# GLA block with int8 feed-forwards on eight cores: weight splitting and the order of the opening rounds

### What is the reference?

```python
def ffn(x):                      # layer norm first; both operands rounded to int8 levels
    ls, rs = absmax(x, row) / 127, absmax(rhs, column) / 127
    return (round(x / ls) @ round(rhs / rs)) * ls * rs

x = x + 0.5 * ffn(layernorm(x))
n = layernorm(x)                                   # 16384 x 1024
q, k, v = n @ Wq, n @ Wk, n @ Wv                   # 512, 512, 1024 wide; 16 heads
gk = log_sigmoid(n @ Wgk1 @ Wgk2 + bgk2) / 16
for t in rows:                                     # per head
    h = h * exp(gk[t]) + k[t] (x) v[t]
    o[t] = (q[t] * scale) @ h
o = o * rsqrt(mean(o * o) + eps) * gnw * silu(n @ Wg)
x = x + o @ Wo
x = x + 0.5 * ffn(layernorm(x))
```

### What does the change do?

The high parts of Wk go to ScalarE (`act_wkh`). GpSimd drains between the pieces of the low parts of Wv and Wk, and only there. V of the first tile is computed for both halves of the columns in turn, high by high and low by high first, then the second tile is turned, and the products with the low weights come last (`pe_v_first`). VectorE's order in the opening follows that. In the short rounds keys are turned (`pe_tk`, `dve_kt`) ahead of the second tile's next normed rows (`pe_u`, `dve_u`), and ScalarE copies the last half of V ahead of the statistics of the next round.

```diff
--- before.py
+++ after.py
@@ -176,7 +176,7 @@
     chunks8 = [(c,) for c in range(8)]
 
     A_ROUND = (0, 1, 2, 4, 6)
-    for nm in ("a_wvh", "g_wvl", "g_wkh", "g_wk", "v_wfm"):
+    for nm in ("a_wvh", "g_wvl", "a_wkh", "g_wk", "v_wfm"):
         signal(nm, chunks8)
     signal("t_wft", chunks8)
     signal("v_wft", chunks8)
@@ -366,8 +366,6 @@
             if x is UTL and h == 0:
                 e.wait_ge(*(at("v_ul", r, il) if r <= NP else (d_utl[il], 16 * (r - NP))))
             for dt in range(8):
-                if (r, il, h) == (0, 0, 0) and n < 16:
-                    e.wait_ge(*at("g_wvl" if lo else "a_wvh", dt))
                 c = lo * 8 * D + dt * D + h * 512
                 ins = e.matmul(ps, x[:, dt * 256 + il * 128:dt * 256 + (il + 1) * 128], WV[:, c:c + 512],
                                start=(n == 0), stop=(n == 23))
@@ -376,6 +374,25 @@
                     if k == n:
                         other()
         done(ins, "t_v", r, il, h)
+
+    def pe_v_first(e):
+
+        ps = [unit(e, "v", 0, 0, h) for h in range(2)]
+        e.wait_ge(*at("a_uh", 0, 0))
+        for k, (x, lo) in enumerate(((UTH, 0), (UTL, 0), (UTH, 1))):
+            if k == 1:
+                e.wait_ge(*at("v_ul", 0, 0))
+            for h in range(2):
+                for dt in range(8):
+                    if h == 0 and k != 1:
+                        e.wait_ge(*at("g_wvl" if lo else "a_wvh", dt))
+                    c = lo * 8 * D + dt * D + h * 512
+                    ins = e.matmul(ps[h], x[:, dt * 256:dt * 256 + 128], WV[:, c:c + 512],
+                                   start=(k + dt == 0), stop=(k == 2 and dt == 7))
+                if k == 2:
+                    done(ins, "t_v", 0, 0, h)
+            if k == 1:
+                pe_u(e, 0, 1)
 
     def pe_z(e, r):
         if r > NP:
@@ -581,10 +598,8 @@
         pe_busy(e, 24)
         pe_u(e, 0, 0)
         for r in range(NP):
-            pe_v(e, r, 0, 0)
             if r == 0:
-                pe_u(e, 0, 1)
-                pe_v(e, r, 0, 1)
+                pe_v_first(e)
                 pe_z(e, r)
                 pe_v(e, r, 1, 0)
                 pe_gk(e, r)
@@ -594,6 +609,7 @@
                 pe_qk(e, "k", WK, r, 0)
                 pe_f1(e, r + 1, 1)
             else:
+                pe_v(e, r, 0, 0)
                 pe_z(e, r)
                 pe_v(e, r, 0, 1)
                 pe_gk(e, r)
@@ -605,9 +621,9 @@
                 pe_qk(e, "k", WK, r, 0)
             pe_u(e, r + 1, 0)
             pe_qk(e, "k", WK, r, 1)
-            pe_u(e, r + 1, 1)
             for il in range(2):
                 pe_tk(e, r, il)
+            pe_u(e, r + 1, 1)
             for il in range(2):
                 pe_s(e, r, il)
         for r in range(NP, NR):
@@ -985,8 +1001,9 @@
         e.wait_ge(*at("a_abc"))
         dve_apply(e, 0, 0)
         dve_u(e, 0, 0)
-        dve_apply(e, 0, 1)
+        dve_f1(e, 0, 1)
         dve_ul(e, 0, 0)
+        dve_x2(e, 0, 1)
         dve_u(e, 0, 1)
         dve_ul(e, 0, 1)
         for r in range(NP):
@@ -1002,10 +1019,10 @@
             if r == 0:
                 dve_kt(e, r, 0)
             dve_apply(e, r + 1, 1)
-            dve_u(e, r + 1, 1)
             if r > 0:
                 dve_kt(e, r, 0)
             dve_kt(e, r, 1)
+            dve_u(e, r + 1, 1)
             for il in range(2):
                 dve_ul(e, r + 1, il)
         dve_h(e, NP - 1, 1)
@@ -1195,6 +1212,10 @@
         e.wait_ge(d_wv[c], 16)
         done(e.copy(WV[:, c * D:(c + 1) * D], WVS[c]), "a_wvh", c)
 
+    def act_wkh(e, c):
+        e.wait_ge(d_wk[c // 4], 16 * 4)
+        done(e.copy(WK[:, c * KD:(c + 1) * KD], WKS[c]), "a_wkh", c)
+
     def act_setup(e):
         for il in range(2):
             x_load(e, 0, il)
@@ -1248,19 +1269,24 @@
         act_setup(e)
         act_istd2(e, 0, 0)
         act_uh(e, 0, 0)
+        for c in range(6):
+            act_wkh(e, c)
         act_istd2(e, 0, 1)
         for r in range(NP):
-            act_v(e, r, 0, 0)
             if r == 0:
                 act_uh(e, 0, 1)
+                for c in range(6, 8):
+                    act_wkh(e, c)
+                act_v(e, r, 0, 0)
                 act_v(e, r, 0, 1)
                 act_z(e, r)
+                act_istd(e, r + 1)
                 act_v(e, r, 1, 0)
-                act_istd(e, r + 1)
                 act_log(e, r)
                 act_uq(e, r + 1, 0)
                 act_v(e, r, 1, 1)
             else:
+                act_v(e, r, 0, 0)
                 act_z(e, r)
                 act_istd(e, r + 1)
                 act_v(e, r, 0, 1)
@@ -1269,9 +1295,9 @@
                 act_v(e, r, 1, 0)
             act_uq(e, r + 1, 1)
             act_decay(e, r)
-            act_istd2(e, r + 1, 0)
             if r > 0:
                 act_v(e, r, 1, 1)
+            act_istd2(e, r + 1, 0)
             act_istd2(e, r + 1, 1)
             act_uh(e, r + 1, 0)
             for il in range(2):
@@ -1328,6 +1354,13 @@
 
         return [slice(i, i + 256) for i in range(0, n, 256)]
 
+    def apart(e, n):
+
+        for i in range(0, n, 256):
+            if i > 0:
+                e.drain()
+            yield slice(i, i + 256)
+
     def gpsimd_body(e):
         e.iota(ST[:, 1:2].bitcast(I32), [[0, 1]], channel_multiplier=1)
         e.iota(DG[:, 0:128].bitcast(I32), [[1, 128]], channel_multiplier=0)
@@ -1335,18 +1368,17 @@
         for c in range(8):
             e.wait_ge(*at("a_wvh", c))
             hi, lo = WV[:, c * D:(c + 1) * D], WV[:, (8 + c) * D:(9 + c) * D]
-            for p in pieces(D):
+            if c > 0:
+                e.drain()
+            for p in apart(e, D):
                 ins = e.tensor_tensor(lo[:, p], WVS[c][:, p], hi[:, p], ALU.subtract)
             done(ins, "g_wvl", c)
         for c in range(8):
-            e.wait_ge(d_wk[c // 4], 16 * 4)
-            for p in pieces(KD):
-                ins = e.tensor_copy(WK[:, c * KD:(c + 1) * KD][:, p], WKS[c][:, p])
-            done(ins, "g_wkh", c)
-        for c in range(8):
-            e.wait_ge(*at("g_wkh", c))
+            e.wait_ge(*at("a_wkh", c))
             hi, lo = WK[:, c * KD:(c + 1) * KD], WK[:, (8 + c) * KD:(9 + c) * KD]
-            for p in pieces(KD):
+            if c > 0:
+                e.drain()
+            for p in apart(e, KD):
                 ins = e.tensor_tensor(lo[:, p], WKS[c][:, p], hi[:, p], ALU.subtract)
             done(ins, "g_wk", c)
         e.wait_ge(*at("g_wk", 7))
```

### What did one profiled run look like?

The page is one execution under the profiler, slowest core; times in us unless marked ns, Lnnn a source line. Parts: engine busy times, 40 slices in busy tenths (PEclk is TensorE's granted clock), DMA queues, the critical chain, the costliest instruction groups (busy, mean ns, idle before and its releaser), DMA issues.

```text
span 1146.6 us, 22049 instructions; the slowest of 8 cores (1138.6 to 1146.6 us)
## 1 busy us (share of the span) xinstructions
PE 1078.6 (94%) x8499; PEld 698.8 (61%) x8572; DVE 662.0 (58%) x1082; ACT 322.4 (28%) x568; POOL 191.1 (17%) x334
## 2 busy tenths in 40 slices
PE   4778989999999999999899999999999999999997
PEld 3335555668668667757757847847858744444443
DVE  6866656635555555465464474474431467666667
ACT  4721313122432442442441441441441420000000
POOL 0698888810000000000000000000000000000000
PEclk9988989999999999999999999999999999999999
DMA  8614333312212312212222122041036323444442
GB/s 265 169 58 127 111 128 112 129 38 74 57 37 75 57 38 75 38 56 75 33 52 69 25 75 65 23 81 47 2 74 195 101 65 101 129 131 127 144 131 92
DMA packets 89334, 99.79 MB, mean 87 GB/s; under 512 B 66192, under 2 KB 66192, under 8 KB 89232
## 3 DMA queue, kind: packets, MB, share of 16 engines
q1 hardware_dynamic: 67824, 78.46, 24.5%
q0 software_dynamic: 4224, 14.68, 4.0%
q10 hardware_dynamic: 17184, 5.25, 2.4%
HBM read 53.81 MB, written 29.36 MB: 73 GB/s over the span
## 4 chain that ended last, share of the span: by engine, by line
PE 84%; DVE 6%; DMA 3%; issue 2%; DVEq 2%; ACT 2%; POOL 1%; ACTq 0%; SPq 0%; POOLq 0%
PE PS L372 18%; PE PS L419 17%; PE PS L435 15%; PE PS L554 14%; PE PS L345 6%; PE PS L575 4%; DMA UTH<-BC 2%; PE PS L403 2%; PE PS L484 1%; PE PS L503 1%; PE PS L524 1%; PE PS L535 1%; PE PS L448 1%; DVE BC L858 1%; PE PS L511 1%
## 5 line engine op out<-in xcount | busy, mean ns | idle before, releaser
L372 PE MATMUL PS<-WV,UTH 128*128 128x512 bf16 x682 | 162.3, 387 | 16.7 <-DMA UTH<-BC 10.4
L554 PE MATMUL PS<-WV,WQ 128*128 128x512 bf16 x752 | 167.1, 379 | 1.1 <-issue 0.3
L554 PEld LDWEIGHTS PS<-WV,WQ 128*128 128x128 bf16 x768 | 74.9, 98 | 90.7 <-issue 0.7
L435 PE MATMUL PS<-UTH,WG 128*128 128x256 bf16 x1024 | 129.2, 273 | 0.0
L372 PEld LDWEIGHTS PS<-WV,UTH 128*128 128x128 bf16 x704 | 67.0, 99 | 99.6 <-issue 28.6
L1406 POOL TENSOR_SCALAR HBD<-HS,PAR 128x256 f32<-128x256 f32 x32 | 17.9, 572 | 652.8 <-PE PS L511 534.4
L435 PEld LDWEIGHTS PS<-UTH,WG 128*128 128x128 bf16 x1024 | 97.5, 98 | 18.7 <-issue 5.9
L419 PE MATMUL PS<-UTH,WK 128*128 128x256 bf16 x704 | 88.5, 274 | 0.0
L372 PE MATMUL PS<-WV,UTL 128*128 128x512 bf16 x339 | 84.7, 387 | 0.7
L345 PE MATMUL PS<-WF,UQT 128*128 128x512 bf16 x305 | 72.0, 388 | 9.8 <-ACT VS L1106 5.2
L419 PEld LDWEIGHTS PS<-UTH,WK 128*128 128x128 bf16 x704 | 69.4, 99 | 12.3 <-issue 0.6
(11 more groups left out here) (199 smaller groups left out, 1624.7 us busy)
## 6 DMA issues: line engine op xcount, KB each, us to landing
XS<-x SPq DMA_DIRECT2D x20, 512.0 KB, 4.3
x2s<-XS SPq DMA_DIRECT2D x16, 512.0 KB, 3.3
os<-OFS SPq DMA_DIRECT2D x16, 512.0 KB, 2.9
WQ<-os SPq DMA_DIRECT2D x16, 512.0 KB, 6.0
WK<-x2s SPq DMA_DIRECT2D x16, 512.0 KB, 4.8
y<-WK SPq DMA_DIRECT2D x15, 512.0 KB, 2.6
WG<-wf SPq DMA_DIRECT2D x8, 512.0 KB, 14.6
WQ<-wv SPq DMA_DIRECT2D x4, 512.0 KB, 18.6
```

Source lines behind the costliest of these rows:

```text
L372: ins = e.matmul(ps, x[:, dt * 256 + il * 128:dt * 256 + (il + 1) * 128], WV[:, c:c + 512], start=(n == 0), stop=(n == 23))
L435: ins = e.matmul(ps[:, m * 256:(m + 1) * 256], WG[:, c:c + 128], x[:, dt * 256:(dt + 1) * 256], start=(n == 0), stop=(n == 23))
L554: ins = e.matmul(ps, OT[t % 4][:, b:b + 128], WV[:, c:c + 512], start=(n == 0), stop=(n == 23))
```

### What were the times without the change?

| what | value |
|---|---|
| median of 3 runs (lowest to highest) | 1228.94 us (1143.89 to 1283.97) |
| profiled execution: time / span | 1148.13 us / 1146.6 us |
| TensorE busy | 1078.6 us (94%) |
| VectorE, ScalarE, GpSimd busy | 58%, 28%, 17% |
| TensorE busy, granted clock at 54 to 68 us | 9.48 of 14 us, 0.76 |
| the same at 68 to 83 us | 14.88 of 15 us, 1.00 |
| the same at 83 to 93 us | 5.17 of 10 us, 0.83 |
| the same at 93 to 121 us | 23.44 of 28 us, 0.94 |
| the same at 121 to 174 us | 48.52 of 53 us, 0.94 |
| the same at 174 to 221 us | 44.61 of 47 us, 1.00 |
| the same from 221 us | 900.33 of 926 us, 0.99 |

### What did the forecast say?

TensorE, busy 94%, was taken as the bound, with only its idle time and lowered clock in the opening rounds winnable: 10 + 3.5 + 0.5 - 1 = 13 us off 1143.9 and 1148.1 us, giving 1132 us, range 1124 to 1142.

### What happened to the run time?

The kernel now needs 0.91% less time.

| | before | after |
|---|---|---|
| undisturbed runs | 1143.89 and 1144.72 us | 1133.42 to 1134.51 us |
| ratio, 95% interval | | 0.9909 [0.9885, 0.9932] |
| span of the profiled execution | 1146.6 us | 1133.0 us |
| TensorE busy | 1078.6 us (94%) | 1076.5 us (95%) |
| GpSimd busy | 191.1 us | 186.4 us |

The changed kernel takes 1133.73 us (median of four runs), 10.6 us less than the 1144.3 us before. In some executions of any of these kernels the cores of a die are granted a lower clock and the time is longer; the ratio leaves such disturbed runs out, of before those of 1228.94 and 1283.97 us. The profiled execution of before took 1148.13 us, some 4 us more than the two runs in the table, so the spans of the two traces lie 13.6 us apart.

The account below looks back on a forecast made before the run.

Parts of the forecast that it names:

- drains should let VectorE in, another 5.5 us: Opening: drains between GpSimd's pieces let VectorE's long subtraction (6.32 us, its twin 0.75) in, so VectorE gains another 5.5 us.
- If a drain cost as much again: Slower case: 48 drains at 0.63 us each end Wk's low parts near 105 us, the kernel near 1153 us; chance 0.03.
- Opening: 10 us: Opening: VectorE gains 9 to 10 us and TensorE follows, through less waiting and fewer half-clock matmuls; 10 us gained.
- the 2.6 and 4.8 us forecast: Opening: TensorE's waits for Wv's last low part (2.6 us) and VectorE's rounded rows (4.8 us) go.
- the 2 to 3 us forecast for matmuls at half clock: Opening: half-clock matmuls around TensorE's two removed waits give another 2 to 3 us.
- The turn should come about 4 us earlier: Opening: with the low products last, the second tile's turn needs no GpSimd result and comes about 4 us earlier.
- The copy goes ahead, 2.5 us and perhaps 1 us of clock: Second short round: copying V before ScalarE's statistic gains 2.5 us, limited by a bank VectorE empties, and perhaps 1 us of clock.
- Turning keys first loses 1 us: Three rounds: VectorE's product falls between the last key matmul and the turn, losing 0.3 us each, 1 us.
- the copy's 3.5 us: Second short round: the sum's 3.5 us term for the copy of V going ahead in ScalarE's queue.

### Why the time came near the forecast and the parts did not

**The main cause.** Before the change VectorE's first subtraction of the next round was kept out for 6.2 to 8.9 us on every core, until GpSimd had finished the low parts of Wk, and TensorE then waited 3.9 to 7.5 us for the rounded rows (the next round's rows at int8 levels). The change removed that: the subtraction took 0.75 us, the opening (from the first matmul of V to the first feed-forward of the next round) 26.3 us in place of 37.5, and the time fell by 10.6 us, from 1144.3 to 1133.7 us (ratio 0.9909, 0.9885 to 0.9932). Putting Wk's high parts on ScalarE in the kernel before, and nothing else, already brought a ratio of 0.9929 and an opening of 31.3 us, with GpSimd's low parts ending 5.5 us earlier. It is sufficient for most of the gain, not necessary: with those casts back on GpSimd and the rest of the change kept, the ratio was 0.9869.

**The step that failed: "drains should let VectorE in, another 5.5 us."** The 5.5 us did not hang on the drains. Without them, and with the rest of the change, the subtraction took 0.78 to 1.17 us in the middle of undrained pieces and the ratio was 0.9896 for 0.9909. With V in its old order the drains even cost: 0.9953 with them, 0.9919 without, since TensorE waited 3.14 and 2.67 us for the slower low parts of Wv. The prediction took the drains for the remedy because pieces ran back to back beside the long subtraction. To the move of Wk's high parts to ScalarE it gave no term at all, and this move, the only part tried alone, brought most of the gain by itself. Where the subtraction met drained pieces it did get in (0.75 to 1.26 us); whether drains alone would have been enough in the kernel before was not tried.

**"If a drain cost as much again."** The prediction named this as the way to become slower, at 0.63 us for each of 48 drains. It did not happen: GpSimd's low parts, counted from their first piece, ended after 44.9 us with the 46 drains and after 37.7 us without them (medians of eight cores), 0.16 us for each.

**"Opening: 10 us."** Right in size: -11.2 us up to the feed-forward and +0.7 behind it (medians of eight cores). On the two profiled cores TensorE's idle time in the opening fell by 7.1 us, near the 2.6 and 4.8 us forecast; the 2 to 3 us forecast for matmuls at half clock came out at 4.4, as its busy time fell from 29.46 to 25.03 us while the granted clock rose from 0.86 to 1.00. The give-back was not in the sum. The wait for the keys behind the opening stayed at some 4 us, because it hangs on VectorE's chain of scan, sum, statistics and product, which starts with TensorE's own result, comes earlier with it and keeps its length: from the first feed-forward to the end of that wait it took 14.4 us before and 14.6 after on the profiled cores. But the eight matmuls behind that wait now took 3.5 us in place of 2.9 (medians), and the new order of the turns added some 0.5 us.

**"The turn should come about 4 us earlier."** Right: with the low products last the turn came 2.8 us earlier, 3.9 us counted from V's first matmul, and VectorE started 3.5 us earlier. In the time it was worth little: without drains the old order of V had an opening 3.8 us longer (29.4 for 25.6) and a ratio of 0.9919 for 0.9896, whose intervals overlap, because the stretch behind, with a shorter wait for the keys and on most cores the full clock after it, gave 3.7 us back.

**"The copy goes ahead, 2.5 us and perhaps 1 us of clock."** Mis-sized; it was worth nothing that can be measured. With the copy alone in its old place the ratio was 0.9908 and the second short round took 50.9 us for 50.6. With the old place TensorE waited 2.3 to 3.5 us for ScalarE, with the new one 2.1 to 3.1 us for VectorE, which empties the bank that the keys need. The prediction named that bank, and then priced the gain from one core's rows: the round was 3.1 us shorter on the profiled cores, 1.9 on the median core, and the run shows that little of this is the copy's. It went with the clock: with Wk's high parts alone moved, and the copy where it was, TensorE waited 2.6 to 3.8 us for it and the round still took 49.9 us for 52.5, at a full granted clock (1.00) on five cores, where before it was 0.94 or 0.97 on all.

**"Turning keys first loses 1 us."** A little more than forecast. From the last key matmul's end to the next round's V it took 3.58 us in each round before, and 1.5 us more over the three rounds after (medians of eight cores, 12.3 for 10.7): TensorE now waits 0.94 us for VectorE's product in each round. That order was not tried by itself.

**The time.** The prediction counted from 1143.9 and 1148.1 us and forecast 13 us less, 1132 us, with a change within 2% at 0.91. The runs gave 1133.7 us, 0.9% less; the 13 us were 2.4 too many. That the sum came so near is in part luck: the drains' 5.5 us came without the drains, the copy's 3.5 us did not come, and the 1.9 us that the second short round gained went with a higher clock and not with the copy.

**What stays open.** Why VectorE was kept out in some kernels and let in in others. With Wk's high parts alone moved, it came 7.21 us after the start of the low parts and was kept out to their end (3.44 us); with V in the old order, no drains and the rest of the change it came 7.21 us after the start of the same undrained pieces too, and took 0.91 us, while on two other cores of that kernel, where it came later, it was kept out to the end (1.73 and 1.77 us). Why the clock fell behind some waits and not behind others of the same length is open as well. The new order of V alone, and the drains alone, on the kernel before were not tried.

### What carries over to other kernels?

Before breaking up a burst on the engine that holds another one out, see when the burst ends and what can be taken off it: 5.5 us less work ahead of it did most of what three remedies did together. Price a removed wait by the next thing the waiting unit needs, here a bank that VectorE empties, and on the median core, not on one core's rows. And follow the displaced work: what GpSimd does while VectorE scans was worth 1.1 to 1.3 us in the scan. With that, the stretch behind the opening became 3.8 us shorter at a full clock on seven cores; how much of the rest is owed to the shorter scan was not taken apart.

### What did the runs show of the hardware?

VectorE's subtraction can be kept out to the end of a row of back-to-back GpSimd instructions, and not for one of them only: on all eight cores of before it ended 0.5 us after the row's end, having stood there for 8 pieces or more of 0.63 us. The Trainium skill ("SBUF — State Buffer", Who interferes with whom) says that the two engines share a port pair, that a `tensor_scalar` can enter a mode that uses it, and that whichever issues first has the pair for its whole instruction. The trace agrees that the later one stands still, and goes further: GpSimd's next pieces went first too. It need not be so: beside the same undrained pieces, in the changed kernel without drains, the subtraction took 0.78 to 1.17 us.

Four scans of 128x256 with two inputs in SBUF took 2.68 us on all eight cores while GpSimd computed nothing, and 3.75 to 3.98 us beside its casts and subtractions. This agrees with the same section, by which an instruction of VectorE with two such inputs collides with a GpSimd instruction that reads SBUF.

A drain between pieces of GpSimd cost 0.16 us on the mean of 46: a chunk of Wv of four pieces took 3.10 to 4.09 us with 0.16 us of idle behind it, where 16 undrained pieces took 11.95 us, or 2.99 us for four, and the 16 pieces of Wk took 15.1 us for 11.1.

After TensorE had waited 3.99 us for the keys its next matmuls ran at the lower of its two clock levels (3.57 us for eight, at a granted clock of 0.50); after a wait of 0.95 us they ran at the full one (1.89 us). The length of the wait alone does not decide it: after 3.60 us eight such matmuls took 3.57 us in the kernel before, after 3.67 us 1.89 us in the one with Wk's high parts alone moved.
